# Walking a sorted edge list by (group, block) passes that read a ring, instead of by items that each gather their own tile

**Profiler page.** One profiled execution on the slowest core, in us unless ns is written; L12 is line 12 of the kernel. 1 busy time (PEld: TensorE's weight loads), 2 busy tenths in 40 slices (PEclk: granted clock), 3 DMA queues, 4 the chain that ended last, 5 costly groups with the idle time before them and its releaser, 6 DMA issues. The chain is left out here.

```text
span 2405.1 us, 59954 instructions
## 1 busy us (share of the span) xinstructions
PE 1883.3 (78%) x11541; PEld 1311.3 (55%) x11542; DVE 1896.5 (79%) x4847; ACT 1641.6 (68%) x5236; POOL 1708.3 (71%) x1755
## 2 busy tenths in 40 slices
PE   6777777877787778777777888787878777877869
PEld 2334555655565555555555555565556555555544
DVE  7767877887787878778877887788878787877866
ACT  4455776776677677767666776677667667776736
POOL 5327777777777777777777777777777777777714
PEclk9898999999999999999999999999999999999979
DMA  8866444444444444444444444444444444444428
GB/s 238 236 176 183 123 117 121 118 120 119 121 118 120 118 121 117 119 118 119 119 119 122 119 121 118 121 119 119 117 122 118 118 119 121 119 117 119 111 79 244
DMA packets 425639, 312.84 MB, mean 130 GB/s; under 512 B 280975, under 2 KB 370556, under 8 KB 425078
## 3 DMA queue, kind: packets, MB, share of 16 engines
q0 software_dynamic: 81984, 225.10, 32.8%
q1 hardware_dynamic: 343350, 85.12, 16.0%
HBM read 279.20 MB, written 34.48 MB: 130 GB/s over the span
## 5 line engine op out<-in xcount | busy, mean ns | idle before, releaser
L713 POOL DMA_INDIRECT kvr<-kv_rows,erec x1664 | 1614.4, 970 | 507.8 <-issue 494.7
L1009 PE MATMUL p_e<-we,at 128*128 128x512 f32 x832 | 483.3, 664 | 416.5 <-DVE val L844 413.2
L839 DVE TENSOR_TENSOR kvr<-kvr,p_e 128x512 f32<-128x512 f32 x416 | 283.9, 683 | 381.2 <-DMA kvr<-kv_rows,erec 248.1
L1020 PEld LDWEIGHTS p_qd<-qt,st 128*128 128x128 f32 x3328 | 428.7, 200 | 244.0 <-issue 243.3
L904 ACT ACTIVATE onehot<-iota_f,erec 128x128 f32<-128x128 f32 x1664 | 526.4, 389 | 8.6 <-DMA erec<-item_edges 8.6
L1020 PE MATMUL p_qd<-qt,st 128*128 x3328 | 489.1, 292 | 0.0
L1043 PE MATMUL p_ag<-wv,onehot 128*128 128x132 f32 x3280 | 462.7, 283 | 26.1 <-DVE acc L741 16.3
L741 DVE TENSOR_TENSOR acc<-acc,p_ag 128x132 f32 x1640 | 457.6, 279 | 32.2 <-PE p_ag L1043 22.3
L1043 PEld LDWEIGHTS p_ag<-wv,onehot 128*128 128x128 f32 x3280 | 416.3, 195 | 38.5 <-DVE acc L741 26.4
L933 ACT ACTIVATE wv<-val,ex 128x33 f32<-128x33 f32 x1664 | 394.7, 313 | 8.9 <-issue 8.9
L1009 PEld LDWEIGHTS p_e<-we,at 128*128 128x128 f32 x832 | 128.5, 194 | 497.0 <-issue 403.1
(11 more groups left out here) (147 smaller groups left out, 1297.4 us busy)
## 6 DMA issues: line engine op xcount, KB each, us to landing
kvr<-kv_rows,erec POOLq DMA_INDIRECT x1664
araw<-in_edge_attr_dram SPq DMA_DIRECT2D x1536, 16.0 KB
kv_rows<-nodes SPq DMA_DIRECT2D x13, 896.0 KB, 4.4
skip<-skip_rows SPq DMA_DIRECT2D x24, 256.0 KB, 3.4
x<-in_x_dram SPq DMA_DIRECT2D x24, 256.0 KB, 3.7
out_dram<-res SPq DMA_DIRECT2D x24, 256.0 KB, 2.7
skip_rows<-nodes SPq DMA_DIRECT2D x13, 448.0 KB, 5.7
xs<-in_x_dram SPq DMA_DIRECT2D x29, 128.0 KB, 3.4
```

Of the source, the lines that this page charges most:

```text
L713: nc.gpsimd.indirect_dma_start(out=kvr[:, s % SLOTS, i, :], out_offset=None, in_=kv_dram, in_offset=bass.IndirectOffsetOnAxis(ap=erec[:, j ...
L839: V.tensor_tensor(kpart, kpart, pe_, ALU.add).then_inc(k_done, 1)
L1009: T.matmul(p_e[:], at[:], we4[:].rearrange("a i c -> a (i c)"), start=True, stop=True).then_inc(e_ps, 1)
L1020: last = T.matmul(p_qd[:, i * P:(i + 1) * P], st[:, i, :], qt[:, bass.ds(blocks[i], 1), :].rearrange("p a d -> p (a d)"), start=True, stop ...
```

**Timings so far.**

| quantity | value |
|---|---|
| time, median of 3 runs | 2391.78 us (2390.52 to 2394.83) |
| span of the profiled execution | 2405.1 us |
| busy of the span: PE, VectorE, ScalarE, GpSimd | 1883.3, 1896.5, 1641.6, 1708.3 us |
| gathers (`kvr<-kv_rows`) on GpSimd | 1,664 |
| queries `p_qd<-qt,st`, sums `p_ag<-wv,onehot` on PE | 489.1, 462.7 us busy |
| edge terms `p_e<-we,at` on PE | 483.3 us busy |
| value weighing `wv<-val,ex` on ScalarE, on VectorE | 394.7 us (x1664), 232.9 us (x416) |
| from 1000 to 1042 us: busy PE, VectorE, ScalarE, GpSimd | 33.68, 35.67, 32.47, 32.23 us |
| from 2275 to 2300 us: busy GpSimd, its gathers | 4.73 us, 5 |

**Task.**

```python
q, k, v = h @ Wq + bq, h @ Wk + bk, h @ Wv + bv      # (12500, 4, 32)
e = edge_attr @ We                                   # (200000, 4, 32)
kj, vj = k[src] + e, v[src] + e
alpha = einsum('ehc,ehc->eh', q[dst], kj) / sqrt(32)
ex = exp(alpha - segment_max(alpha, dst)[dst])
alpha = ex / (segment_sum(ex, dst)[dst] + 1e-16)
agg = segment_sum(vj * alpha[:, :, None], dst)
out = agg + (h @ Wskip + bskip)
```

**Change tried.** The edges are walked as groups of 256 edges (two tiles). A pass is one group and one block of destination nodes that it touches; there are 782 groups and 880 passes, two passes to a step, so 440 steps. The tiles are gathered once, in order of the edge list, four to a transfer pair (391 pairs), into a ring of eight groups; so are the attributes. A pass reads its group from the ring at an address that is worked out from a register. SyncE waits for the landings of both and counts them up in two semaphores (`attr_seen`, `landed`), for which ScalarE and VectorE wait by a register's value. ScalarE copies the attributes of a step's two groups into a tile of fixed place. Keys and values get their edge terms in one instruction for each pass. The two tiles of a pass are summed in PSUM, so that VectorE adds one sum for each pass to `acc`. VectorE weighs all four tiles. The penalties and places are now loaded by ScalarE's queue, and the index stage builds tables of groups and passes in place of tables of items. The copy of the last attributes is gone, and so is the use of `p_e` and `p_qd` for sums in the drain.

```diff
-GI = 4
+TG = 2
+GE = TG * P
+NGR = -(-E // GE)
+PB = 2
+GI = PB * TG
-NBATCH = -(-(NT + NB - 1) // BI)
-NI = NBATCH * BI
-NG = NI // GI
+BP = BI // TG
+NBATCH = -(-(NGR + NB - 1) // BP)
+NP_ = NBATCH * BP
+NG = NP_ // PB
+NPAIR = -(-NGR // PB)
...
+        def passes_at(engine, n):
             return nc.values_load_multi_w_load_instructions(
-                brow[0:1, bass.ds(GI * n, GI)], engines=[engine], ...
+                srow[0:1, bass.ds(SW * n, SW)], engines=[engine], ...
+        def ring_place(group):
+            return group & (PB * SLOTS - 1)
...
         @block.sync
+            def step(turn, s):
+                m = PUNR * turn + s
+                slot, extra = s % SLOTS, 1 if isinstance(m, int) and m == NPAIR - 1 else 0
+                if not isinstance(m, int) or m >= SLOTS:
+                    used = passes_of(EngineType.SP, m - SLOTS)
+                    wait_apart(sp, setup, (stage_done, used & 1023))
+                load_attributes(m, slot)
...
+                sp.wait_ge(attr_in[slot], 16 * (PUNR // SLOTS * turn + s // SLOTS + 1 + extra))
+                sp.sem_inc(attr_seen, 1 + extra)
+                if not isinstance(m, int) or m >= 1:
+                    arrived(turn, s - 1)
+            def arrived(turn, s, extra=0):
+                sp.wait_ge(kv_in[s % SLOTS], 16 * GI * (PUNR // SLOTS * turn + s // SLOTS + 1))
+                sp.sem_inc(landed, 1 + extra)
...
         @block.gpsimd
             def step(turn, s):
-                n = UNR * turn + s
-                wait_apart(pool, setup, (alpha_done, n - SLOTS + 1), *batch)
-                for i in range(GI):
-                        out=kvr[:, s % SLOTS, i, :], ...
+                m = PUNR * turn + s
+                if not isinstance(m, int) or m >= SLOTS:
+                    used = passes_of(EngineType.Pool, m - SLOTS)
+                    wait_apart(pool, setup, (kv_done, used & 1023))
+                for g in range(PB):
+                    for t in range(TG):
+                            out=kvr[:, s % SLOTS, g, t * 2 * D:(t + 1) * 2 * D], ...
...
         @block.vector
             def step(turn, s):
-                    dve.wait_ge(kv_in[slot], 16 * GI * (UNR // SLOTS * turn + s // SLOTS + 1))
-                    V.tensor_tensor(kpart, kpart, pe_, ALU.add).then_inc(k_done, 1)
-                    V.tensor_tensor(val[:, s % RING, :, :, 0:C], kvr[:, slot, :, D:2 * D]..., p_e[:]..., ALU.add).then_inc(v_done, 1)
+                values = passes_at(EngineType.DVE, n)
+                groups = groups_of(n, values)
+                dve.wait_ge(e_ps, n + 1)
+                wait(dve, alpha_done, n)
+                wait_apart(dve, setup, (landed, values[0] & 1023))
+                for i in range(PB):
+                    V.tensor_tensor(val[:, ks:vs + 1:vs - ks, TG * i:TG * (i + 1), :, 0:C],
+                                    kvf[:, bass.ds(ring_place(groups[i]) * (TG * 2 * D), TG * 2 * D)]...,
+                                    p_e[:, i * TG * D:(i + 1) * TG * D]....broadcast_to([P, 2, TG, H, C]), ALU.add).then_inc(kv_done, 1)
...
         @block.scalar
-            def weigh_last(turn, s):
-                for h in range(H):
-                    last = S.activation(wv[:, s % 2, GI - 1, ...], val[...], ACT.Copy, scale=ex[...])
+            def stage(turn, s):
+                values = passes_at(EngineType.Activation, n)
+                groups = groups_of(n, values)
+                wait_apart(act, setup, (attr_seen, values[0] & 1023))
+                wait(act, at_ps, n)
+                for i in range(PB):
+                    S.activation(staged[:, i * AW:(i + 1) * AW], araw[:, bass.ds(ring_place(groups[i]) * AW, AW)], ACT.Copy
+                                 ).then_inc(stage_done, 1)
...
                 copies(turn, s + 1)
+                stage(turn, s + 2)
...
         @block.tensor
-                for i in range(GI):
-                    last = T.matmul(sum_bank(turn, s + LAG, i), onehot[:, s % RING, i, :],
-                                    wv[:, s % 2, i, :], start=True, stop=True)
+                for i in range(PB):
+                    for t in range(TG):
+                        k = TG * i + t
+                        last = T.matmul(sum_bank(s + LAG, i), onehot[:, s % RING, k, :], wv[:, s % 2, k, :],
+                                        start=t == 0, stop=t == TG - 1)
```

More of the change, by code:

```diff
@@ L71, in live, with index_and_nodes @@
     return not isinstance(group, int) or 0 <= group < NG
-def index_and_nodes(nc, x, src, dst, attr, wq, bq, wk, bk, wv, bv, wskip, bskip, dram, qt, acc, ident, brow):
-    kv_dram, skip_dram, dst_dram, src_dram, tag_dram, pen_dram, cp_dram, erec_dram, brow_dram, tail_dram = dram
+def index_and_nodes(nc, x, src, dst, attr, wq, bq, wk, bk, wv, bv, wskip, bskip, dram, qt, acc, ident, rows):
+    kv_dram, skip_dram, dst_dram, src_dram, tag_dram, pen_dram, cp_dram, loc_dram, row_dram = dram
+    srow, lrow = rows[0:1, :], rows[32:33, 0:NPAIR]
     NQ = 4 * D
-    FULL = (NT // P) * P
-    REST = E // P - FULL
-    LAST = E - (FULL + REST) * P
+    GFULL = (NGR // P) * P
+    GREST = E // GE - GFULL
+    GLAST = E - (GFULL + GREST) * GE
+    SFULL = (NT // P) * P
+    SREST = E // P - SFULL
+    SLAST = E - (SFULL + SREST) * P
     with ExitStack() as ctx:
@@ new lines, in _ @@
+                for u in range(TG):
+                    pool.dma_start(pen_rows[:, :, u, 0:P], tagp[:, :, u * P:(u + 1) * P]).then_inc(pen_out, 16)
+                    pool.dma_start(pen_rows[:, :, u, P:P + 1], tagn[:, :, (u + 1) * P - 1:(u + 1) * P],
+                                   allow_slow_non_contiguous=True).then_inc(pen_out, 16)
+                pool.wait_ge(tr_sb, TRS)
+                pool.dma_start(src_dram, srct[:].rearrange("e c t -> e (c t)")).then_inc(idx_out, 16)
+                pool.wait_ge(tr_sb, TRS + TRL)
@@ L367, in _ @@
                 link(V.tensor_reduce(bsum[:], cmp2, axis=AX.X, op=ALU.add))
[L368 to L371, removed]
+                link(V.tensor_scalar(bf, bsum[:], -1.0, None, ALU.add))
+                link(V.tensor_tensor(tf[:], ifl[:], bf, ALU.subtract))
+                V.tensor_scalar(b128[:], bf, float(P), None, ALU.mult)
+                V.tensor_scalar(btag[:], bf, float(PAD + 1), None, ALU.mult)
                 V.tensor_copy(ti[:], tf[:]).then_inc(ti_ready, 1)
+                V.tensor_scalar(lb[:], dt_i[:, :, GE - 1], 7, None, ALU.arith_shift_right).then_inc(chain, 1)
+                done[0] += 1
+                dve.wait_ge(chain, done[0])
+                link(V.tensor_tensor(lb[:], lb[:], iint[:], ALU.add))
+                link(V.tensor_scalar(tabf[:, 1, :], lb[:], 1.0, None, ALU.add))
+                link(V.tensor_scalar(lb[:], ti[:], 1, None, ALU.arith_shift_right))
+                V.tensor_scalar(tabf[:, 2, :], lb[:], 1.0, None, ALU.add).then_inc(chain, 1)
+                done[0] += 1
                 for m in range(CB, AHEAD):
@@ L420, in _ @@
                     dve.wait_ge(pen_ready, i + 1)
-                    V.tensor_reduce(cp[:, i, :], near, axis=AX.X, op=ALU.add).then_inc(cp_ready, 1)
+                    V.tensor_reduce(cp[:, i, :, :].rearrange("p u c -> p c u"), near.rearrange("p c (u e) -> p c u e", u=TG),
+                                    axis=AX.X, op=ALU.add).then_inc(cp_ready, 1)
                 dve.wait_ge(small_ps, 1)
-                V.tensor_copy(bti[:], p_i[0:NC, 0:P]).then_inc(small_sb, 1)
+                steps = [p_i[0:NC, k * P:(k + 1) * P].rearrange("c (n u) -> c n u", u=PB) for k in range(3)]
+                V.tensor_scalar(tabi[:, :, 1:SW], steps[0], 1.0, None, ALU.add).then_inc(small_sb, 1)
+                V.tensor_copy(tabi[:, :, 0], steps[2][:, :, PB - 1]).then_inc(small_sb, 1)
+                V.tensor_copy(ltab[:], steps[1][:, :, PB - 1]).then_inc(small_sb, 1)
                 dve.wait_ge(caps, 2)
+                dve.wait_ge(cp_ps, 1)
                 for d in range(2):
[L426 to L429, removed]
+                    for u in range(TG):
+                        V.tensor_copy(cpx[:, d, :, :, (1 - d) + u:(1 - d) + BI:TG],
+                                      p_c[0:NC, (d * TG + u) * P:(d * TG + u + 1) * P].rearrange("c (q t) -> c q t", q=QB).unsqueeze(2)
+                                      .broadcast_to([NC, QB, H, BP])).then_inc(cp_sb, 1)
                 with dve.Fori(MID, PAIRS - 1) as turn:
@@ L477, in _ @@
                     pair(turn)
[L479 to L485, removed]
+                for m in range(TRS):
+                    w = min(4, NTC - 4 * m)
+                    act.wait_ge(tr_ps, m + 1)
+                    S.activation(srct[:, 4 * m:4 * m + w, :].rearrange("e c t -> e (c t)"), p_tr[m % 2][:, 0:w * P], ACT.Copy).then_inc(tr_sb, 1)
+                for m in range(TRL):
+                    w = min(2, NC - 2 * m)
+                    act.wait_ge(tr_ps, TRS + m + 1)
```

(135 more changed lines are left out.)

370 lines of the change are left out of this document (167 added, 203 removed).

**Forecast.** GpSimd's gathers were taken to bound the edge stage. From 2391.8 us, minus 127 for 100 fewer gathers, plus 10 for register loads and waits, plus 20 for uneven passes and relay: 2295 us, range 2255 to 2385.

**Outcome.** Slower: a run takes 10.9% more time than it did.

The changed kernel took 2654.56 us (2652.22 to 2658.68, four runs) beside 2393.31 us before: a ratio of 1.1092, 95% interval 1.1074 to 1.1109. It is slower by 261 us; the forecast was 2295 us.

A forecast was written before the change was run, and what follows sets the result against it.

The forecast's parts named there:

- GpSimd's gathers bound the kernel before: Edge stage: 1,664 gathers at 1.275 us each, 2,122 us of the span, set the pace; other engines follow.
- 100 gathers fewer: GpSimd, edge stage: 1,564 gathers in place of 1,664, at 1.275 us each, take 127 us off.
- The other engines can follow at 4.53 us a step: Edge loop, 440 steps: VectorE needs 4.4 us of the 4.53 us for each step, so it fits, narrowly.
- Register loads: 10 us, on GpSimd: GpSimd: a register load and a wait by register for each of 391 pairs add 10 us, an estimate.
- SyncE's relay of the landings: Edge loop: the landing relay through SyncE, together with uneven passes, costs 20 us, an estimate, with so little slack.
- the uneven passes: Edge loop: uneven passes share with the landing relay one allowance of 20 us, an estimate.
- The way to the other side: VectorE, TensorE, ScalarE chain: steps stay at 5.1 us, 24 more cost 122 us, 2514 us; chance of slower 0.13.

**Why the prediction was wrong.**

The main cause of the 261 us: the new step loop hangs on what the in-order queues of ScalarE and VectorE issue, and not on what the engines compute. Two items make it up. Five transfers in each batch of 8 steps, of the penalties that the softmax's scans read, were moved from SyncE's queue into ScalarE's: issued for the first batch only, the kernel took 2460.7 us in place of 2654.6 us, 194 us less. And each step's register loads fetch three words, which takes 0.70 to 0.77 us a load: with four words loaded in place of three (0.31 to 0.34 us a load) and the penalty transfers gone as well, it took 2316.5 us, another 144 us less, where the kernel before took 2401.0 us beside it. From the same table, with three words loaded, it took 2491.6 us, so the word count alone is worth 175 us there. The two items, removed in this order, add up to 338 of the 360 us that lay between the forecast and the result.

Point by point:

- **GpSimd's gathers bound the kernel before, 1.275 us each.** Right. With one gather of four left out, the kernel before fell from 2397 to 2174 us.
- **100 gathers fewer take 127 us off.** Right in kind, hidden in the changed kernel: GpSimd then waited 377 us for VectorE between 300 and 2400 us. With both items removed that wait was 42 us in 1,800 us, and the time was 84 us below that of the kernel before (2401.0 us beside it). A gather with its idle time then took (1558.3 + 481.3) / 1564 = 1.30 us, a little more than the 1.275 us I used.
- **The other engines can follow at 4.53 us a step.** This is the step that failed. For the loop of before it was nearly true: with a quarter of its gathers left out it ran at 4.55 us a step. For the changed loop I summed busy time, 4.4 us on VectorE and less than before on ScalarE. That sum was not too small (VectorE was busy for 1522.6 us in 2,100 us, 3.9 us a step), but busy time does not count issuing. The changed loop took 5.42 us, 4.96 us without the penalty issues, and 4.65 us with short loads as well.
- **Register loads: 10 us, on GpSimd.** Mis-sized and in the wrong place. GpSimd's own load of one word took 0.29 us; whatever it cost is within the step from 1.275 to 1.30 us a gather above, at most 45 us in sum. The loads of VectorE (two a step) and ScalarE (one) mattered, at twice the price they had before; I had put them at nothing, because no wait of the kernel before showed a cost. There VectorE's load took 0.34 us, and that queue had 0.6 us a step to spare. TensorE's load was never left out alone; with it still at 0.77 us, and without ScalarE's load, VectorE's second one and the penalty transfers, the kernel took 2318.3 us.
- **The penalty loads.** They are in the diff, and the forecast does not name them. In the kernel before they stood in SyncE's queue, and from 300 to 2200 us no engine waited for anything that this queue issues. On ScalarE their issue, about 2.5 us, stands between the one-hot matrices of one step and the attribute copy of the next, and TensorE and VectorE wait for that copy in turn. The loss was larger than the 55 x 2.5 = 137 us of issue. After a wait of 2.35 us TensorE's granted clock was 0.50, its lower level of 1.2 GHz, and the edge terms took 2.07 us where they took 1.10 us at full clock; the mean granted clock of the execution was 0.929 with the penalty issues and 0.964 without. Of the surplus of 57 us, 31 us match stops of VectorE, one in 16 steps, which came to 132.0 us with the penalty issues and 101.0 us without, for a cause that stays open. How the rest divides between the clock and other delays was not measured.
- **SyncE's relay of the landings (it counts what has landed, and VectorE waits for the count) and the uneven passes: 20 us.** VectorE's waits that are put down to SyncE's count come to 68 us in 2,100 us, but 51.7 us of them are the stops of once in 16 steps, which the kernel before has too; 16 us are left, and 18 us in 1,800 us in the run of 2316.5 us. The relay was never taken away, so its own price stays open; with both items out of the way only some 20 us above the forecast are left for it and the rest.
- **The way to the other side** that I named, a chain lengthened by register loads, waits and relay with GpSimd waiting, is what happened, and with 13 chances in 100 it was held too small. I priced it at a step of no more than 5.1 us, and it took 5.42.

The Trainium skill, in "DMA: Bandwidth & Descriptors", section "Issuing engines are not separate DMA queues", says that issuing from another engine saves only the time on the sequencer, usually small beside the transfer. The runs agree that there is a time on the issuing queue, 0.38 us for a penalty transfer. How long those transfers took to land, with which the page compares it, no run here shows. Small or not beside the transfer, it was not small for the kernel, since an engine of the chain stood behind it: up to 194 us here. The same page, in "Latency and other measured facts", gives a floor of about 600 ns for a `tensor_load`; here a load of one word took 0.27 to 0.29 us and one of four words 0.31 to 0.34 us, so the measurement stands against it, while the loads of three words, 0.70 to 0.77 us, lie above it.

Moving loads earlier was no cure. With VectorE's two loads placed together before its reduce, and ScalarE's before its copies, the kernel took 2770.5 us. The likely reason, not shown apart from ScalarE's move: two loads in a row, 1.5 us, outlast the one instruction of 0.7 us that covers them. And ScalarE's load alone was a side cost: without it, and without the wait and register work around it, 35 us went, while leaving out VectorE's second load on top took another 107 us.

**What to carry to other kernels.**

Before work is moved so that another engine must keep up with less time, add to that engine's busy time what its queue issues: register loads, address arithmetic (0.04 to 0.07 us an operation on VectorE here) and transfers, each at the duration that its own line in the trace has, and ask which instruction runs beside it. Transfers belong in a queue that no engine's critical instruction stands behind; leaving out five issues a batch on ScalarE, 0.38 to 0.47 us each, made the kernel 194 us faster here. Look at the duration of a register load whenever its shape changes: one unused fourth word was worth 144 to 175 us.

**What the runs showed of the hardware that was not expected.**

- A register load of three words took 0.75 us on VectorE, 0.70 us on ScalarE and 0.77 us on TensorE; of four words 0.34, 0.31 and 0.33 us; of one word 0.29 us on GpSimd and 0.27 us on SyncE. The start of the row made no difference to the load (0.746 us on VectorE from rows of 12 bytes, 0.748 us from rows of 16 bytes). Why three words cost more than four is not shown.
- A penalty transfer held ScalarE's queue for 0.38 us (median), the transfer of the carries for 0.47 us, and in the timeline shown no other instruction of ScalarE ran beside them. On SyncE, in the kernel before, a penalty transfer held the queue for 0.37 us.
- After 2.35 us of idle time the granted clock of TensorE was 0.50 over the next 2.0 us that were looked at. It had fallen while TensorE still waited: 1.00 from 1008.0 to 1008.5 us, 0.63 from 1008.5 to 1009.1 us.
- Once in 16 steps VectorE stood still for 3.2 to 5.4 us, in the kernel before, in the changed kernel and in the run without penalty issues alike; why is not shown.
